# A decoder layer with experts: the batch loop turned so that one batch's feed-forward part runs among the next batch's self-attention

### What does this kernel compute?

```python
x = _layernorm(x + attn(x))            # 16 query heads of 16, 4 key/value heads, full softmax
x = _layernorm(x + xattn(x, ctx))      # 16 heads of 64, causal softmax, keys and values from ctx
x = _layernorm(x + ffn(x))

# ffn, on all 4096 tokens together
gu = x @ shared_gate_up_w                                   # 256 -> 2 * 512
shared = _silu(gu[:, :512]) * gu[:, 512:] @ shared_down_w * _sigmoid(x @ shared_gate_w)
probs = softmax(x @ gate_w)                                 # 64 experts
w, idx = top_k(probs, 8)                                    # normalised weights
# each expert keeps its first 128 tokens: silu(gate) * up, down, times w
y = (routed experts' outputs, summed per token) + shared
```

### What was edited?

The loop now runs from one cross-attention to the next self-attention: a first stage (head and self-attention of batch 0), 7 turns, and a last stage (cross-attention and feed-forward part of batch 7). In a turn:

- the next batch's head is placed inside the cross-attention (after steps 7, 11, 15, 19), its first two `M` after the last steps;
- `o2` (in halves), the second norm, `gate`, `ug`/`uu` (before: `up`), `keys`, `down` and four `pick` of this batch are placed between the next batch's `M` and `X`;
- `ug` and `uu` go through G instead of S;
- x and ctx are also given turned by the host, so `xT` and `cT` and their copies go;
- the query and key copies have 48 rows of parts (high-high, low-high, high-low) and one row for the maxima, and stand twice in the tiles, in rows 0.. and rows 64..; head j of a pair multiplies with rows 64 j onwards only;
- each group of heads has its own place for queries (before: three places for four groups).

```diff
-BESIDE_STEPS = {STEPS: [("xT", 1), ("xT", 0)], STEPS + 1: [("cT", 1), ("cT", 0)]}
+def loop_stage(engine):
+    t = [("x1T", c) for c in range(DC)]
+    t += cross_attention_timeline(engine, {7: [HEAD[0]], 11: [HEAD[1]], 15: [HEAD[2]], 19: [HEAD[3]]},
+                                  {STEPS + 1: [("M", PAIRS[0])], STEPS + 2: [("M", PAIRS[1])]})
+    t += [("o2h", 0)]
+    t += self_attention_timeline(2, {
+        3: [("o2", 0)], 5: [("o2h", 1)], 7: [("o2", 1)], 9: [("V2", 0), ("ln2", 0)], 10: [("V2", 1), ("norm2", 0)],
+        11: [("x2T", 0), ("x2T", 1), ("V2", 2)]}, {
+        1: [("gate", 0)], 3: [("ug", 0)], 4: [("uu", 0)], 6: [("ug", 1)], 7: [("uu", 1)], 8: [("keys", 0)],
+        9: [("V2", 3)], 11: [("ug", 2)], 12: [("uu", 2)], 14: [("ug", 3)], 15: [("uu", 3)], 17: [("V2", 4)],
+        19: [("down", 0)], 21: [("V2", 5), ("pick", 0)], 23: [("down", 1), ("pick", 1)], 25: [("pick", 2)],
+        26: [("V2", 6)], 27: [("pick", 3)]})
+    return t + first_norm(engine, [("V2", 7), ("K2", 0), ("K2", 1)])

-                dst = q_slots[g % 3]
-                for blk, part in enumerate((0, 1, 0, 1)):
+                for j in range(2):
+                    for blk, part in enumerate((0, 1, 0)):
+                        row = 64 * j + blk * HD1
+                        sp.dma_start(q_slots[g][row:row + HD1, :, :].bitcast(F32),
+                                     q_parts[part, 4 * g * HD1:4 * (g + 1) * HD1, :].rearrange("(a j d) n -> j d a n", j=2, d=HD1)[j]
+                                     ).then_inc(q1_in[g], 16)

-                            nc.tensor.matmul(scores(b, "M", n, j), q_slots[g % 3][:, 2 * (i % 2) + j, (i // 2) * P:(i // 2 + 1) * P],
-                                             k1st[:, g, :], start=True, stop=True).then_inc(s_ready, 1)
+                        rows = slice(64 * j, 64 * j + KS)
+                        nc.tensor.matmul(scores(at, "M", n, j), q_slots[g][rows, i % 2, (i // 2) * P:(i // 2 + 1) * P],
+                                         k1st[rows, g, :], start=True, stop=True).then_inc(s_ready, 1)

-                            nc.tensor.matmul(scores(b, "X", n, j), k1st[:, g, (i // 2) * P:(i // 2 + 1) * P],
-                                             q_slots[g % 3][:, 2 * (i % 2) + j, :], start=True, stop=True).then_inc(s_ready, 1)
+                        rows = slice(64 * j, 64 * j + KS + 1)
+                        nc.tensor.matmul(scores(at, "X", n, j), k1st[rows, g, (i // 2) * P:(i // 2 + 1) * P],
+                                         q_slots[g][rows, i % 2, :], start=True, stop=True).then_inc(s_ready, 1)

-                        for j in range(2):
-                            product(scores(b, "up", n, j), [supw[:, c, j * FS + n * P:j * FS + (n + 1) * P] for c in range(DC)],
-                                    [xT[:, c, :] for c in range(DC)]).then_inc(s_ready, 1)
+                elif kind in ("ug", "uu"):
+                    col = (FS if kind == "uu" else 0) + n * P
+                    product(bank(at, kind, n), [supw[:, c, col:col + P] for c in range(DC)],
+                            [xT[:, c, :] for c in range(DC)]).then_inc(g_ready, 1)

-            with pe.Fori(0, B) as b:
-                for kind, n in order:
+            for kind, n in first_stage("tensor"):
+                if (kind, n) not in HEAD:
+                    part(FIRST, kind, n)
+            with pe.Fori(0, B - 1) as b:
+                at = stage("loop", b, b, b + 1)
+                for kind, n in loop_stage("tensor"):
+                    part(at, kind, n)
+            for kind, n in last_stage("tensor"):
+                part(LAST, kind, n)

+    "ctx_1024": lambda c: c.transpose(0, 2, 1),
+    turned = _np.ascontiguousarray(_np.asarray(inputs["x"]).transpose(0, 2, 1))
```

More of the change, by code:

```diff
@@ L1 @@
+from collections import namedtuple
 from contextlib import ExitStack
@@ L36, with self_attention_timeline @@
 TURNS = E // EU
-def self_attention_timeline():
-    pairs = [(g, i) for g in range(KV1) for i in range(2 * NT)]
+PAIRS = [(g, i) for g in range(KV1) for i in range(2 * NT)]
+def self_attention_timeline(begun, beside_m, beside_x):
     order, later = [], []
[L49 to L53, removed]
-            order.append(("NT", 0))
[L55 to L59, removed]
+    for m in range(begun, AHEAD):
+        order.append(("M", PAIRS[m]))
+        if m == 2 * NT + 1:
+            order.append(("NT", 0))
+        order += beside_m.get(m, [])
+    for x, (g, i) in enumerate(PAIRS):
+        if x + AHEAD < len(PAIRS):
+            order.append(("M", PAIRS[x + AHEAD]))
+            if PAIRS[x + AHEAD][1] == 2 * NT - 1:
+                later.append((x + 2, ("NT", PAIRS[x + AHEAD][0])))
         order.append(("X", (g, i)))
@@ L67, in self_attention_timeline, with first_norm, cross_attention_timeline @@
             later += [(x + 3, ("E1", g)), (x + 5, ("SM", g)), (x + 7, ("RS", g))]
[L69 to L81, removed]
-BESIDE_STEPS = {STEPS: [("xT", 1), ("xT", 0)], STEPS + 1: [("cT", 1), ("cT", 0)]}
-def cross_attention_timeline(engine):
+        order += beside_x.get(x, [])
+    last = KV1 - 1
+    assert {event for _, event in later} == {("PV1", (last, NT - 1)), ("E1", last), ("SM", last), ("RS", last)}
+    return order + [("PV1", (last, NT - 1)), ("E1", last)] + beside_x.get("E1", []) + [("SM", last), ("RS", last)]
+def first_norm(engine, fill):
+    ln1 = [("ln1", 0), ("norm1", 0)]
+    return [("o1", i) for i in range(2)] + (ln1 + fill if engine == "vector" else fill + ln1)
+CROSS = {"tensor": ("SKT", "SQT", "STV", "ShT"),
+         "scalar": ("TSK", "TSQ", "TSV", "TSh"),
+         "vector": ("SRTKp", "SRTQ", "SRTp", "SRTh")}
+def cross_attention_timeline(engine, beside, tail):
     order = [("Q2", 0)]
@@ L113, in cross_attention_timeline @@
                 order.append(("pick", EARLY + n // 2))
+            if letter == "h":
+                order += beside.get(n, [])
+        order += tail.get(n, [])
     return [event for event in order if event[0] != "pick" or event[1] < CAP // 8]
[L117 to L141, removed]
-    return t
@@ L146 @@
[L146 to L149, removed]
-def build(nc, x, ctx, Wq1, bq1, Wk1, bk1, Wv1, bv1, Wo1, bo1, WQ, WK, WV, WO, bQ, bK, bV, bO,
[L153 to L162, removed]
-    for kind, n in order:
[L164 to L177, removed]
@@ new lines, in last_stage @@
+def last_stage(engine):
+    t = [("x1T", c) for c in range(DC)] + cross_attention_timeline(engine, {}, {})
+    t += [("o2h", 0), ("o2", 0), ("o2h", 1), ("o2", 1), ("ln2", 0), ("norm2", 0)] + [("x2T", c) for c in range(DC)]
+    t += [("gate", 0), ("ug", 0), ("uu", 0), ("ug", 1), ("uu", 1), ("keys", 0), ("pick", 0), ("ug", 2), ("uu", 2), ("pick", 1),
+          ("ug", 3), ("uu", 3), ("pick", 2), ("down", 0), ("pick", 3), ("down", 1)]
+    return t
+G_USES = ("q1", "k1", "v1", "V2", "NT", "SM", "RS", "o1", "x1T", "Q2", "K2", "PV2", "o2h", "x2T", "gate", "keys", "ug", "uu", "down")
@@ new lines, with numbered, stage @@
+S_USES = ("M", "X", "S2")
+HI_PARTS = ("q1", "k1", "K2", "Q2")
+Stage = namedtuple("Stage", "g s hi half_g half_s base_hi batch after")
+def numbered(events, kinds):
+    return {event: i for i, event in enumerate([event for event in events if event[0] in kinds])}
+def build(nc, x, ctx, Wq1, bq1, Wk1, bk1, Wv1, bv1, Wo1, bo1, WQ, WK, WV, WO, bQ, bK, bV, bO,
+          gate_w, sgate_w, sup_w, sdown_w, eup_w, edown_w, turned_x, out):
+    tables = {}
+    for name, timeline in (("first", first_stage), ("loop", loop_stage), ("last", last_stage)):
+        tables[name] = [numbered(timeline("tensor"), G_USES), numbered(timeline("tensor"), S_USES),
+                        numbered(timeline("scalar"), HI_PARTS)]
+        assert len(tables[name][0]) % 2 == 0 and len(tables[name][1]) % 2 == 0
+    def stage(name, number, batch, after):
+        before = [0, 0, 0]
+        if name != "first":
+            step = [len(t) for t in tables["loop"]]
+            start = [len(t) for t in tables["first"]]
+            before = [start[0] // 2 + number * (step[0] // 2), start[1] // 2 + number * (step[1] // 2),
+                      start[2] + number * step[2]]
+        return Stage(*tables[name], *before, batch, after)
+    FIRST = stage("first", 0, None, 0)
+    LAST = stage("last", B - 1, B - 1, None)
@@ L334, in build @@
         k1_in = sem("k1_in")
-        q1_in = [sem(f"q1_in{i}") for i in range(3)]
-        nm_in = [sem(f"nm_in{i}") for i in range(3)]
+        q1_in = [sem(f"q1_in{i}") for i in range(KV1)]
+        nm_in = [sem(f"nm_in{i}") for i in range(KV1)]
         z_copied = sem("z_copied")
@@ new lines, in g_bank, with g_sem, earlier_stage_read, earlier_stage_issued @@
+        def g_bank(at, use, n):
+            return G[:, at.g[use, n] % 2, :]
+        def g_sem(at, use, n):
+            return g_done[at.g[use, n] % 2]
+        def earlier_stage_read(eng, at):
+            for parity in range(2):
+                eng.wait_ge(g_done[parity], 1 + at.half_g)
```

(144 more changed lines are left out.)

918 lines of the change are left out of this document (391 added, 527 removed).

### What did one profiled run look like?

The page is one execution under the profiler, slowest core; times in us unless marked ns, Lnnn a source line. Parts: engine busy times, 40 slices in busy tenths (PEclk is TensorE's granted clock), DMA queues, the critical chain, the costliest instruction groups (busy, mean ns, idle before and its releaser), DMA issues.

```text
span 2441.5 us, 34233 instructions
## 1 busy us (share of the span) xinstructions
PE 2051.8 (84%) x10431; PEld 1211.2 (50%) x10431; DVE 1408.9 (58%) x3309; ACT 965.8 (40%) x2336; POOL 276.6 (11%) x259
## 2 busy tenths in 40 slices
PE   5988898988988898989998898889898899856561
PEld 2455545554555445554555454554555445535450
DVE  4467474847475555847384647656584738553334
ACT  1646144532554163523453155515362345402223
POOL 3000000000000000000000000000000000007885
PEclk8999999999999999999999899989999999979986
DMA  8200400013000400040000300040003100058987
GB/s 217 71 1 1 85 19 1 1 37 66 3 1 1 94 10 1 1 85 19 1 1 25 71 10 1 1 94 10 1 1 69 35 1 1 9 120 221 215 206 234
DMA packets 81236, 124.83 MB, mean 51 GB/s; under 512 B 11548, under 2 KB 54812, under 8 KB 80392
## 3 DMA queue, kind: packets, MB, share of 16 engines
q1 hardware_dynamic: 65208, 89.43, 15.2%
q0 software_dynamic: 15824, 32.94, 6.0%
HBM read 83.34 MB, written 38.44 MB: 50 GB/s over the span
## 4 chain that ended last, share of the span: by engine, by line
PE 56%; DVE 15%; issue 12%; DMA 7%; ACT 7%; POOL 1%; SPq 1%; DVEq 1%; ACTq 0%; POOLq 0%
PE G L761 25%; DMA sum<-xT,idx_add 6%; PE T L841 5%; PE T L910 5%; PE S L761 5%; PE S L831 4%; PE S L818 4%; DVE negmax L1244 3%; DVE negmax L1147 3%; ACT probs L1022 3%; PE S L900 2%; ACT parts L1062 2%; PE G L918 2%; PE G L855 1%; DVE pT L468 1%
## 5 line engine op out<-in xcount | busy, mean ns | idle before, releaser
L1244 DVE TENSOR_REDUCE negmax<-S 128x1 f32<-128x512 f32 x512 | 322.8, 684 | 114.1 <-PE S L818 87.5
L1082 ACT ACTIVATE pT<-S 128x512 f32<-128x512 f32 x512 | 276.5, 598 | 180.7 <-PE S L831 178.9
L1022 ACT ACTIVATE probs<-S,negmax 128x128 f32<-128x128 f32 (+3 forms) x512 | 265.0, 527 | 173.6 <-DVE negmax L1147 172.7
L910 PE MATMUL T<-ident,probs 128*128 128x128 f32 x1280 | 190.8, 280 | 78.2 <-DVE probs L1156 37.9
L910 PEld LDWEIGHTS T<-ident,probs 128*128 128x128 f32 x1280 | 139.2, 141 | 194.2 <-DVE probs L1156 148.8
L1147 DVE TENSOR_REDUCE negmax<-S 128x2 f32<-128x256 f32 (+3 forms) x256 | 209.0, 816 | 30.0 <-PE S L900 30.0
L668 POOL TENSOR_SCALAR varps<-mv 128x4 f32<-128x4 f32 x16 | 3.7, 230 | 1734.7 <-DVE mv L1169 1734.7
L900 PE MATMUL S<-k2s,parts 64*128 64x128 f32 (+3 forms) x1536 | 188.2, 350 | 0.0
L761 PE MATMUL G<-xT,wq 128*128 128x512 f32 x328 | 176.3, 668 | 10.6 <-ACT xT L1010 10.6
L1156 DVE TENSOR_SCALAR probs<-probs,rrow 128x128 f32<-128x128 f32 (+3 forms) x512 | 174.9, 384 | 9.1
L761 PE MATMUL G<-wo,zT 128*128 128x256 f32 x768 | 169.0, 380 | 7.0 <-ACT zT L1012 7.0
(11 more groups left out here) (174 smaller groups left out, 3012.4 us busy)
## 6 DMA issues: line engine op xcount, KB each, us to landing
zT<-fn_expert_gate_up_w_dram SPq DMA_DIRECT2D x64, 256.0 KB, 3.4
q_parts<-parts SPq DMA_DIRECT2D x36, 256.0 KB, 2.2
q1st<-q_parts SPq DMA_DIRECT2D x68, 128.0 KB
pT<-L_ffn_expert_down_w_dram SPq DMA_DIRECT2D x64, 128.0 KB, 3.8
token_table<-x2s POOLq DMA_DIRECT2D x8, 640.0 KB, 8.2
xs<-in_x_dram SPq DMA_DIRECT2D x9, 512.0 KB, 6.7
cs<-in_ctx_dram SPq DMA_DIRECT2D x9, 512.0 KB, 9.2
k1st<-k_parts SPq DMA_DIRECT2D x36, 128.0 KB, 3.6
```

The source lines that it names most:

```text
L910: i = nc.tensor.transpose(T[:, j, kt * P:(kt + 1) * P], probs[:, n % 3, j, kt * P:(kt + 1) * P], ident[:])
L1022: nc.scalar.activation(probs[:, n % 3, j, 0:w], s_slot("S2", n)[:, j, 0:w], ACT.Exp, bias=negmax[:, n % 4, j:j + 1], accum_out=rowsum[:, n ...
L1082: nc.scalar.activation(p1[:, i // 2, 2 * (i % 2) + j, :], s_slot("X", n)[:, j, :], ACT.Exp).then_inc(s_sem("X", n, j), 1)
L1244: nc.vector.tensor_reduce(negmax1[:, g % 2, h:h + 1, i // 2], s_slot("M", n)[:, j, :], AX_X, ALU.max, negate=True).then_inc(s_sem("M", n, ...
```

### What were the times without the change?

| what | value |
|---|---|
| median of 3 runs | 2442.97 us |
| the profiled execution | 2443.2 us |
| its span | 2441.5 us |
| PE busy | 2051.8 us (84%) |
| DVE busy | 1408.9 us (58%) |
| ACT busy | 965.8 us (40%) |
| POOL busy | 276.6 us (11%) |
| chain that ended last | PE 56%, DVE 15%, issue 12%, DMA 7%, ACT 7% |

### What happened to the run time?

Slower: a run takes 1.0% more time than it did.

The changed kernel takes 2467.35 us (median of 4 runs, 2464.6 to 2473.64) against 2444.24 us: a ratio of 1.010 with an interval of 1.0077 to 1.0123. It is slower by about 1%, where I had forecast 9.6% faster.

The account below looks back on a forecast made before the run. TensorE was taken to bound the batch nearly everywhere. Idle 12 + clock 3 + M and X 14 + transposes 2 = 31 us a turn, 217 in seven, plus 18 for first and last stages: 2443 - 235 = 2208 us, range 2140 to 2290.

Parts of the forecast that it names:

- M and X side by side give 14 us a turn, all of it from M.: M and X: two halves of the array run side by side, 14 us a batch, half of M's time, nothing for X.
- The clock gives back 3 us a turn.: Feed-forward stretch: granted clock 0.86 follows PE's gaps; at 0.96 its 32.6 us would be some 3 us shorter.
- 12 of 14.9 us of idle time come back.: TensorE idle around the norm (6.1 us), in feed-forward (5.4) and self-attention (3.4): 12 of 14.9 us expected back.
- the gate's chain as a risk: VectorE: gate's chain and picks stand between maxima, and TensorE waits for those through only two slots; no separate size.
- The first and last stages give 18 us.: First and last stages gain by M and X once, and the last drops an unused head: 18 us.
- The transposes: Transposes of x and ctx: 16 at 0.15 us, 2 us a turn saved.
- My strongest way to slower: Feed-forward pieces delay maxima, nothing overlaps, VectorE's 18.6 us add in 7 turns: +130 against 60 us, 2510; slower 0.04.

### Why was the prediction wrong?

**The main cause: a lower clock of TensorE and a new gap.** The change did save work on TensorE, some 11.4 us in each of the seven turns of the loop (an estimate: busy time times granted clock, 230.0 us a turn before, 218.6 after). Two losses took more than that: the lower clock 8.2 us a turn by the same estimate, and idle time 5.9 us (27.1 to 33.0). So a turn became 2.7 us longer, and TensorE's mean granted clock fell from 0.945 to 0.896. Each loss has an origin that was undone by itself.

- *Fewer rows in M and X.* The change cuts the rows of the array that they multiply with from 128 to 48 or 49. With 64 rows for each head, the same list and the same columns, the kernel took 2448.5 us, 1.0% below the changed one, and what the clock costs fell from 17.7 to 14.6 us a turn by the estimate above. More sharply: with both heads in the same 48 rows, one after the other, it took 2545 us, and with 128 rows, as many matmuls of the same length, 2445 us (neither computes the two heads' scores apart). In the first self-attention, where no feed-forward work lies, the first of these was granted 0.50 (1.2 GHz of 2.4) from 60 to 90 us with TensorE busy 30.00 of 30 us, the second 0.89. The changed kernel has 0.52 there, the kernel before 0.96.
- *A new gap behind the gate.* After the gate's logits M and X wait for a maximum that VectorE takes only after the gate's chain; TensorE idles 7.5 to 8.0 us in each turn. Three value projections moved into this place, no work added or taken away, brought the time to 2422.7 us, 2.0% below the changed kernel. The waits for maxima in a turn went from 10.3 to 3.4 us, and the mean turn from 269.3 to 261.8. Most of this loss is thus idle time; some 2.4 us a turn of it, by the estimate above, is clock.

With both undone the kernel took 2401.0 us, 1.9% faster than before. So these two losses explain why the change lost, and more than that.

In the turn from 562.18 us TensorE idled up to 583.27 us and worked on from there; the clock was 0.50 until 590 us and 1.00 from 592 on. The Trainium skill ("TensorE: Matmul & The Clock Gate", Part 1) calls the throttled clock the default, which activity releases, and the trace of the gap agrees. The table of advice in the Trainium skill's page "TensorE: Matmul & The Clock Gate" ("Why this matters for your kernels") says to keep TensorE busy to reach full clock. Here this case differs: with both heads in the same 48 rows TensorE was busy without a gap for 85 us and stayed at 0.50. The measurement decides; being busy was not enough here, rows counted too. What the chip counts was not shown. With 64 rows the added rows held zeros or constants on one side and zeros or left-over values on the other; with 128 they also held the second head's data. What they hold was not varied apart from their number, and the kernels with more rows also load rows of zeros, which was not run with 48 rows.

**Step by step.** I had forecast 31 us less in a turn of 266.3 us; the mean turn became 2.7 us longer.

1. *"M and X side by side give 14 us a turn, all of it from M."* Their busy time fell from 49.5 to 36.8 us, 12.7 us: M from 28.2 to 19.8 where I had 14 less, and X from 21.4 to 17.0 where I had nothing, so the sum came close by luck. The Trainium skill ("TensorE: Matmul & The Clock Gate", Part 3) describes matmuls in different row groups as running at the same time. The trace agrees: at the lower clock a pair of X took 0.79 us side by side and 1.22 one after the other. The step from busy time to end time failed, and it is the largest error. With 64 rows side by side the kernel took 2448.5 us, with 128 rows one after the other 2444.6: against the form with full rows this term was worth nothing (or about minus 4 us) instead of 112 us in 8 batches. I estimate that 4.1 us a turn of it went to the clock (14.6 us lost while busy against 10.6) and 2.2 us to idle time; where the rest went was not traced. Against 48 rows one after the other, which have the low clock too, side by side saved 78 us.
2. *"The clock gives back 3 us a turn."* It took 8 us more instead (9.6 to 17.7 us a turn, the estimate above). I took the clock of 0.86 in the feed-forward stretch for a thing of that place and its gaps, though the stretch around the norm had more idle time (6.1 of 35 us) and a clock of 1.00. The mean clock of a turn fell from 0.96 to 0.91, and rose to 0.93 with 64 rows, to 0.93 with the gap filled and to 0.95 with 128 rows.
3. *"12 of 14.9 us of idle time come back."* TensorE's idle time in a turn rose from 27.1 to 33.0 us, and none of it came back even with the gap filled and 64 rows (27.0 us). I named the gate's chain as a risk, but put no price on it, though 8.76 us of `up` products covered it before and the diff took the four banks away from them. The interleaving itself does help: at 128 rows it saved 7.8 us a turn, 54 us in all, against the same blocks one after the other (2444.6 against 2498.9 us).
4. *"The first and last stages give 18 us."* The first stage lost 10.5 us. Its first X came 5.3 us earlier than before (53.92 against 59.25 us), yet from there to the norm's root it took 86.8 us instead of 71.0. Two kernels with the same first stage took 82 us, so 4 to 5 us belong to this one execution (at 2473.6 us it is 6 above its median); with 64 rows it was 73.8 and 76.5 us. So most of the loss goes with the rows. Behind the last first norm the changed kernel took 446.5 us against 445.3, so the last stage gave nothing either, which was not looked into.
5. *Left out: the price of the new places.* The part from first norm to second grew from 135.5 to 152.2 us. New in it were some 5 us of M, 3.9 us of the head (`k1`, `v1`; `q1`, 4 us, stood there before as well) and 2.9 us of value projections, against 2 us of transposes that went. Block after block with 128 rows, where no M lies in that part, it is 147.0 us, 11.5 us more than before: 5.5 us of them TensorE's busy time and 6.0 its idle time. So the cross-attention did not hide the head; how much of this is the head's was not run apart.
6. *The transposes* gave their 2 us of busy time, as forecast.

With 64 rows and the gap filled the mean turn is 259.8 us, 6.8 less than before where I had forecast 31. Idle time is as before, so 12 us of the forecast are missing there; the busy time is 6.6 us less where 19 were forecast, and the clock still costs an estimated 13.5 us a turn against 9.6. What else keeps it from 2208 us stays open.

My strongest way to slower was that nothing overlaps, 2510 us. The outcome was on its side but not by its mechanism: overlap existed, and was outweighed by the clock and the one long wait.

### What carries over to other kernels?

Running two matmuls side by side, each with fewer rows, lowers TensorE's busy time, and its granted clock can fall with it; compare the clock of the stretch, not only its busy time, before booking the saving. A long serial chain on VectorE needs work for TensorE behind it that needs neither VectorE's queue nor the banks it must free: when work is moved, look first at which gap it covered where it stood. Price what a new place costs in the target stretch as well as what leaves the old one.

### What was new about the hardware?

A TensorE that was busy all the time stayed at half its clock for 85 us while it ran matmuls of 48 and 49 rows, 512 columns wide, with products of 128 rows and 32 columns between them (the kernel with both heads in the same 48 rows). It was at 1.00 from 145 us on; value projections of 128 rows by 128 columns, 512 wide, had begun at 143.6 us. With rows of 64 side by side the stretch from 60 to 90 us was granted 0.78, with 128 rows one by one 0.89. More rows cost a matmul no more time: the median of an M is 497 ns with 48 rows in the changed kernel and 495 ns with 128 in the kernel before.
